# Two field couples looked up by one-hot matmuls instead of gathered, a ring of kernel chunks, and a new order of sums and transposes

## The chip, the core and the metric

The kernel runs on one core of one Trainium2 chip. The metric is the device time of one execution in microseconds (us). The engines are TensorE (PE; its weight loads are listed apart as PEld), VectorE (DVE), ScalarE (ACT), GpSimd (POOL) and the sync engine (SP), which here only issues loads. All are fed by 16 DMA engines.

## The reference

A recommendation tower over a batch of 512: 32 fields, each a row of 64 numbers looked up in a table, every pair of fields combined through its own 64x64 matrix, then three dense layers.

```python
e = jnp.stack([tbl_0[ids[:, 0]], ..., tbl_31[ids[:, 31]]], axis=1)        # 512 x 32 x 64
rows, cols = np.triu_indices(32, k=1)                                     # 496 pairs
p, q = e[:, rows, :], e[:, cols, :]
pij = jnp.einsum('bpe,dpe,bpd->bp', p, kernel, q)                         # kernel 64 x 496 x 64
z = pij @ W.T + b                                                         # 512 x 256
h = jnp.concatenate([z, dense_ctx], axis=1)
h = jnp.maximum(h @ W_top1 + b_top1, 0.0)                                 # 512
h = jnp.maximum(h @ W_top2 + b_top2, 0.0)                                 # 256
y = h @ W_top3                                                            # 512 x 1
```

The tables have 1000 to 125000 rows. Eight of them have 1000 rows, among them those of fields 0, 1, 2 and 5. All numbers are 32 bits wide.

## The kernel before

The batch is worked in two halves of 256 columns (`h` = 0, 1), the fields in 16 couples of two neighbours. A half has four kinds of work.

**Gathers.** GpSimd issues one indirect DMA for each field and each 128 rows of the batch (L297): four for a couple and half, 128 in all, couple by couple in one queue, half 0 first. They put rows of the tables into `emb`, and they start when the list of ids has been loaded (L266).

**Transposes.** TensorE turns a couple's 256 rows into `et` layout, two transposes into one memory bank `TP` (L413); ScalarE copies the bank into `et` (L309). The bank is used by one couple at a time.

**Steps.** A half has 64 steps. One step multiplies four 64x128 kernel blocks with couples in `et`: four matmuls of 256 columns, two at a time side by side in the array, as each uses 64 of its 128 rows (L430). VectorE multiplies the result with the other couples of the pair (`multiply`, L353) into one of 8 slots of `prod`. Three slots of PSUM (two banks each) hold results of steps. The kernel's blocks lie in 16 chunks of 512 KB, one for every four steps, which SP loads into `kw`: four at once, and each later one when a certain step is done. All 16 stay in `kw` and are used again in half 1.

**Sums.** After every four steps a "sums" item adds the products over the 64 rows, with eight matmuls against `sel` (L445), four side by side in strips of 32 columns, into bank `ACC`; after 32 steps ScalarE copies the bank to `pij` (L313). The dense layers of half 0 (z L457, h1 L490 and L493, h2 L501, y L509) are put between steps of half 1; those of half 1 end the kernel.

The order on TensorE, VectorE and ScalarE is one list, `PLAN`, written by `make_plan`; each engine goes through it in order and waits on counts. Before, the sums of four steps stand behind the second step after them (`SUM_LAG` 2). A couple of the first eight stands ahead of the step before the first that needs it, later ones one step earlier; couples 0 to 3 stand ahead of step 0 of each half. First uses by step: couples 0 to 2 in step 0, couple 3 in 1, 4 in 4, 5 in 6, 6 in 8, 7 in 11, 8 in 16, 9 in 20, 10 in 24.

Of the kernel before, what the change touches and what calls it, by code (L numbers as in the profile page):

```python
# [14 lines left out]
P = 128  # L15
# [14 lines left out]

QUADS = COUPLES // 4
CHUNKS = 16
CHUNK_COLS = 1024
FIRST_CHUNKS = 4
CHUNK_LEAD = 12
# [4 lines left out]
SUM_LAG = 2  # L40
PROD_SLOTS = 8
# [3 lines left out]
MLP_LOADS = 9  # L45


def half_steps():

    steps, at = [], 0
    for a in range(QUADS):
        for n in range(4 * a, 4 * a + 4):
            for b in range(a):
                steps += [("pair", n, 4 * b + 2 * part, at + 2 * part) for part in range(2)]
                at += 4
            if n % 4 >= 2:
                steps.append(("pair", n, 4 * a, at))
# [8 lines left out]
SUMS = N_STEPS // SUM_STEPS  # L68
FILLS = N_STEPS // FILL_STEPS
W_CHUNKS = 2 * FILLS  # L70


def make_plan():
# [5 lines left out]
    plan = []  # L79
    after = {}  # L80

    def due(step, *item):
        after.setdefault(step, []).append(item)

    for h in range(HALVES):
# [26 lines left out]
TP_USES = [item for item in PLAN if item[0] == "couple"]  # L112


def completes_fill(b):
    steps = SUM_STEPS * (b + 1)
    return steps % FILL_STEPS == 0


PIJ_ORDER = [item for item in PLAN if item[0] == "sums" and completes_fill(item[2])]  # L120


def fill_taken(h, f):

    last = FILL_STEPS * (f + 1) // SUM_STEPS - 1
    return PIJ_ORDER.index(("sums", h, last)) + 1
# [7 lines left out]
def kernel_block(k, i, j):  # L134

    block = k[:, pair_index(i, j), :]
    return block if i < j else block.T

# [9 lines left out]
def chunk_weights(k):  # L148
# [3 lines left out]
    for step in STEPS:  # L152
        for x, (m, n) in enumerate(groups_of(step)):
            at = (step[3] + x) * P
            for jj in range(2):
                rows = slice(jj * D, (jj + 1) * D)
                if step[0] == "diags":
                    f = 2 * (m, n)[jj]
                    if jj == 0:
                        out[rows, at + D:at + P] = kernel_block(k, f + 1, f)  # L160
                    else:
                        out[rows, at:at + D] = kernel_block(k, f, f + 1)
                else:
                    for half in range(2):
                        out[rows, at + half * D:at + (half + 1) * D] = kernel_block(k, 2 * m + half, 2 * n + jj)
# [3 lines left out]
def slot_pairs():  # L169

    rows = [PAIRS] * (W_CHUNKS * P)
    for s, step in enumerate(STEPS):
        fill, at = divmod(s, FILL_STEPS)
        for x, (m, n) in enumerate(groups_of(step)):
            for jj in range(2):
                row = (2 * fill + x) * P + STRIP * (2 * (s % 2) + jj) + 2 * (at // 2)
                if step[0] == "diags":
                    f = 2 * (m, n)[jj]
                    rows[row + 1 - jj] = pair_index(f, f + 1)
                else:  # L180
                    for half in range(2):
                        rows[row + half] = pair_index(2 * m + half, 2 * n + jj)
# [3 lines left out]
def build(nc, ids, tables, k_chunks, w_t, b_pair, w1, w1_dense, b1, w2, b2, w3, dense_t, out):  # L186
    with ExitStack() as ctx:
# [9 lines left out]
        kw = sb("kw", [P, CHUNKS * CHUNK_COLS])  # L197
        prod = sb("prod", [P, PROD_SLOTS, 2, 2 * HB])
        pij = sb("pij", [P, HALVES, W_CHUNKS, HB])
        ident = sb("ident", [P, P])  # L200
        sel = sb("sel", [P, 2 * STRIP - 2])
        w_sb = sb("w_sb", [P, W_CHUNKS, D1])
# [16 lines left out]

        ps = ctx.enter_context(nc.psum_tensor("ps", [P, 8, BATCH], F32))  # L220
        ACC, TP = 6, 7

# [10 lines left out]
        chunk_loaded = [sem(f"chunk_loaded{c}") for c in range(CHUNKS)]  # L233
# [26 lines left out]

        @block.sync
        def _(sp):
            def load_chunk(c):
                sp.dma_start(kw[:, c * CHUNK_COLS:(c + 1) * CHUNK_COLS], k_chunks[c]).then_inc(chunk_loaded[c], 16)

            sp.dma_start(ids_sb[:, :, :], ids).then_inc(ids_loaded, 16)  # L266
            for c in range(FIRST_CHUNKS):
                load_chunk(c)
            for c in range(FIRST_CHUNKS, CHUNKS):

                at = min(i for i, step in enumerate(STEPS) if step[3] + 4 > c * 8)
                sp.wait_ge(t_ready, max(at - CHUNK_LEAD, 1))
                load_chunk(c)
# [6 lines left out]
            for load in mlp_loads:  # L280
                sp.dma_start(*load).then_inc(mlp_loaded, 16)
# [5 lines left out]
        def _(pool):  # L287
# [52 lines left out]
        def _(dve):  # L340
            def multiply(h, i):
                kind, n, m, at = STEPS[i]
                s = h * N_STEPS + i
                t = banks("step", h, i)
                dve.wait_ge(t_ready, s + 1)
                if s >= PROD_SLOTS:
                    dve.wait_ge(pairs_summed, (s - PROD_SLOTS) // SUM_STEPS + 1)
# [5 lines left out]
                nc.vector.tensor_tensor(prod[:, s % PROD_SLOTS, :, :].rearrange("p j (g b) -> p j g b", b=HB),  # L353
# [5 lines left out]
            nc.vector.memset(sel[D:P, STRIP - 1:STRIP], 1.0).then_inc(sel_ready, 1)  # L359
            dense_lo_parts = ((dense_x, dense_raw, P // 2, P), (dense_w, w1d_raw, P // 4, P // 2),  # L360
# [28 lines left out]
        def _(pe):  # L389
# [15 lines left out]

            def transpose_couple(h, c):
# [10 lines left out]
            def contract(h, i):  # L417
                step = STEPS[i]
                kind, n, m, at = step
# [132 lines left out]
```

## Time and profile before

| what | value |
|---|---|
| median of three runs | 251.47 us (250.67 to 252.27) |
| the profiled execution | 251.59 us |
| its span, from the first to the last instruction | 249.8 us |
| TensorE busy | 224.9 us, 90% of the span |
| VectorE / GpSimd / ScalarE busy | 153.3 / 122.2 / 23.1 us |
| moved by DMA | 15.02 MB |
| mean granted clock of TensorE | 0.952 of full speed |

The span is what the trace covers; the execution's own time has 1.79 us more around it. Busy shares are averages over stages that differ: in the first 35 us TensorE mostly waits, later it doesn't.

### The profile page before, as it was taken

To read this page: it belongs to the slowest core of one execution; us is meant where nothing else is said; L and a number is where in the kernel's file an instruction comes from. 1 tells how busy PE (TensorE), PEld (TensorE's weight loads), DVE (VectorE), ACT (ScalarE), POOL (GpSimd) and SP (SyncE) were. 2 spreads that over 40 slices of the span, in tenths; PEclk is the share of its full clock that TensorE was granted. 3 is DMA by queue.
4 is the path that set the end of the run, shared out by engine and by line. 5 is a ranking of instruction groups with operands and counts; after the bars stand their busy time and mean duration, and the time that the engine had idled before them with its cause. 6 is when DMAs were issued, how large, how long until landed. Compare 5 with 4: busy or idle time off the path is not lost.

```text
span 249.8 us, 4139 instructions
## 1 busy us (share of the span) xinstructions
PE 224.9 (90%) x1732; PEld 140.1 (56%) x1732; DVE 153.3 (61%) x138; ACT 23.1 (9%) x53; POOL 122.2 (49%) x134
## 2 busy tenths in 40 slices
PE   6112969999999999999899999999999999999896
PEld 6001725555556656656348675666566555556484
DVE  0000555777787777878954333777887877877320
ACT  2000100000001000020121302000001000000021
POOL 5777777777777777777777777710000000000000
PEclk9655688999999999999999999999999999999999
DMA  6411133333333333851111111100000000000000
GB/s 224 159 26 26 42 98 111 110 113 111 113 110 112 113 110 113 300 173 29 21 29 26 26 29 26 26 13 0 3 1 3 0 3 0 0 3 0 3 0 0
DMA packets 8371, 15.02 MB, mean 60 GB/s; under 512 B 2977, under 2 KB 3617, under 8 KB 8354
## 3 DMA queue, kind: packets, MB, share of 16 engines
q1 hardware_dynamic: 4258, 10.56, 12.3%
q0 software_dynamic: 4096, 4.20, 8.5%
q8 instruction: 14, 0.23, 0.4%
q14 instruction: 3, 0.02, 0.0%
HBM read 14.75 MB, written 0.00 MB: 59 GB/s over the span
## 4 chain that ended last, share of the span: by engine, by line
PE 84%; POOL 9%; issue 3%; DMA 2%; ACT 1%
PE ps L430 46%; PE ps L445 24%; POOL emb L297 9%; PE ps L413 4%; PE ps L457 3%; PE ps L493 3%; PE ps L501 3%; DMA emb<-in_tbl,ids_sb 1%; DMA ids_sb<-in_ids 1%; PE ps L509 1%; PE ps L490 1%; ACT et L309 0%; ACT pij L313 0%; ACT emb L333 0%; ACT y_sb L337 0%
## 5 line engine op out<-in xcount | busy, mean ns | idle before, releaser
L353 DVE TENSOR_TENSOR prod<-ps,et 128x1024 f32<-128x1024 f32 x128 | 149.1, 1218 | 81.5 <-PE ps L430 81.4
L297 POOL DMA_INDIRECT emb<-in_tbl,ids_sb x128 | 121.5, 949 | 40.1 <-issue 38.7
L430 PE MATMUL ps<-et,kw 64*128 64x256 f32 x1024 | 125.1, 390 | 0.0
L430 PEld LDWEIGHTS ps<-et,kw 64*128 64x128 f32 x1024 | 96.3, 190 | 31.9 <-issue 21.6
L445 PE MATMUL ps<-prod,sel 128*32 128x512 f32 x512 | 63.5, 611 | 0.0
L413 PE MATMUL ps<-ident,emb 128*128 128x128 f32 x64 | 14.8, 315 | 20.3 <-DMA emb<-in_tbl,ids_sb 18.6
L445 PEld LDWEIGHTS ps<-prod,sel 128*32 128x32 f32 x512 | 13.8, 110 | 30.1 <-issue 22.0
L413 PEld LDWEIGHTS ps<-ident,emb 128*128 128x128 f32 x64 | 6.9, 148 | 36.3 <-issue 20.0
L309 ACT ACTIVATE et<-ps 128x256 f32<-128x256 f32 x32 | 12.3, 384 | 154.2 <-PE ps L413 154.2
L457 PE MATMUL ps<-pij,w_sb 128*128 128x256 f32 x32 | 7.7, 388 | 0.8 <-ACT pij L313 0.8
L493 PE MATMUL ps<-emb,w_sb 128*128 128x256 f32 x32 | 8.2, 382 | 0.0
L457 PEld LDWEIGHTS ps<-pij,w_sb 128*128 128x128 f32 x32 | 5.8, 190 | 3.0 <-issue 2.4
L501 PE MATMUL ps<-emb,w_sb 128*128 128x256 f32 x32 | 7.3, 382 | 0.0
L501 PEld LDWEIGHTS ps<-emb,w_sb 128*128 128x128 f32 x32 | 6.0, 190 | 1.1 <-issue 0.3
L313 ACT ACTIVATE pij<-ps 128x512 f32<-128x512 f32 x4 | 2.4, 597 | 42.3 <-PE ps L445 42.3
L493 PEld LDWEIGHTS ps<-emb,w_sb 128*128 128x128 f32 x32 | 5.4, 190 | 1.0 <-DVE emb L375 0.4
L465 PE MATMUL ps<-ident 128*128 128x128 f32 x20 | 4.2, 400 | 1.5 <-POOL ident L290 1.5
L465 PEld LDWEIGHTS ps<-ident 128*128 128x128 f32 x20 | 4.0, 309 | 1.5 <-POOL ident L290 1.5
L328 ACT ACTIVATE emb<-ps,b_sb 128x256 f32<-128x256 f32 x6 | 2.8, 474 | 8.4 <-PE ps L493 8.4
L375 DVE TENSOR_SCALAR emb<-ps,bp_sb 128x256 f32<-128x256 f32 x1 | 0.5, 485 | 5.1 <-PE ps L457 5.1
L490 PE MATMUL ps<-dense_x,dense_w 128*128 128x256 f32 x8 | 3.6, 446 | 0.0
L380 DVE TENSOR_SCALAR emb<-ps,b_sb 128x256 f32<-128x256 f32 x2 | 1.0, 483 | 3.3 <-PE ps L493 3.3
(21 smaller groups left out, 13.9 us busy)
## 6 DMA issues: line engine op xcount, KB each, us to landing
kw<-in_k_chunks SPq DMA_DIRECT2D x16, 512.0 KB, 3.5
emb<-in_tbl,ids_sb POOLq DMA_INDIRECT x128, 2.4
w_sb<-in_w SPq DMA_DIRECT2D x2, 512.0 KB
w_sb<-in_w_t SPq DMA_DIRECT2D x1, 512.0 KB
w1d_raw<-in_w_dense SPq DMA_DIRECT2D x1, 256.0 KB
dense_raw<-in_dense_t SPq DMA_DIRECT2D x1, 256.0 KB
ids_sb<-in_ids SPq DMA_DIRECT2D x1, 64.0 KB, 1.8
bp_sb<-in_b_pair SPq DMA_DIRECT2D x1, 1.0 KB
```

Of the source, the lines that this page charges most:

```text
L297: pool.indirect_dma_start(emb[:, bt, f * D:(f + 1) * D], None, tables[f], bass.IndirectOffsetOnAxis(ids_sb[:, f, bt:bt + 1].bitcast(U32), ...
L309: nc.scalar.activation(et[:, item[2], cols(h)], ps[:, TP, 0:HB], ACT.Copy).then_inc(tp_taken, 1)
L328: nc.scalar.activation(h1[:, m, :], banks(*item)[:, m % 2, 0:HB], ACT.Relu, bias=b1_sb[:, m:m + 1]).then_inc(h1_ready[h][m], 1)
L353: nc.vector.tensor_tensor(prod[:, s % PROD_SLOTS, :, :].rearrange("p j (g b) -> p j g b", b=HB), t.rearrange("p j (g b) -> p j g b", b=HB) ...
L413: last = nc.tensor.transpose(ps[:, TP, b * P:(b + 1) * P], emb[:, h * HBT + b, 2 * c * D:2 * (c + 1) * D], ident[:, :])
L430: last = nc.tensor.matmul(t[:, jj, x * HB:(x + 1) * HB], kw[own, (at + x) * P:(at + x + 1) * P], et[own, right, cols(h)], start=True, stop ...
L445: last = nc.tensor.matmul(ps[STRIP * (x % 4):STRIP * (x % 4 + 1), ACC, :], sel[:, STRIP - 2 - 2 * at:2 * STRIP - 2 - 2 * at], prod[:, s % ...
L457: mm = nc.tensor.matmul(banks("z_early", h)[:, m, 0:HB], w_sb[:, c, m * P:(m + 1) * P], pij[:, h, c, :], start=(first and c == chunks[0]), ...
L465: nc.tensor.matmul(ps[:, TP, 0:P], ident[:, :], ident[:, :], start=True, stop=True)
L490: nc.tensor.matmul(to, dense_w[:, m * P:(m + 1) * P], dense_x[:, cols(h)], start=True, stop=False)
L493: mm = nc.tensor.matmul(to, w1_sb[:, kk, m * P:(m + 1) * P], z[:, kk, :], start=False, stop=(kk == ZM - 1))
L501: mm = nc.tensor.matmul(banks("h2", h)[:, m, 0:HB], w2_sb[:, kk, m * P:(m + 1) * P], h1[:, kk, :], start=(kk == 0), stop=(kk == H1M - 1))
```

## The change

- Fields 0, 1, 2 and 5 become couples 0 and 1 (`FIELD_ORDER` exchanges the places of 3, 4 and 5). In half 0 these two couples are no longer gathered. Their four tables (1000 rows of 64) are loaded whole, 125 partitions of eight rows, two on SP's queue and two on ScalarE's. The ids of the half are loaded once into each of 125 partitions (`ids_all`, 512 KB written). VectorE compares all of them with the row numbers that a partition holds, eight `tensor_scalar` instructions of 125x1024 (`onehot`), and TensorE multiplies tables with the one-hot rows: for each couple eight blocks of two matmuls of 256 columns, 125 rows and 64 output columns each, side by side in the array (`look_up`). ScalarE copies the result into `et`. Half 1 is gathered as before, once the look-ups are done.
- `kw` holds eight chunks in place of 16, as a ring. SP loads the 16 chunks in each half: 32 loads. Two go out when the four tables have landed, the others when a step 16 ahead of their use is done and their slot is free. The dense layers' weights go out behind chunk 11.
- Sums stand three steps behind (`SUM_LAG` 3), with 10 slots of `prod`; in half 1 the last four steps are summed as two and two.
- Couples of half 0 below 8 stand behind the step ahead of their first use. All others stand three steps ahead of it, moved up behind a sums item if one stands at most two steps earlier. The dense layers of half 0 are put at other steps (`MLP_AT`).

```diff
...
 CHUNK_COLS = 1024
-FIRST_CHUNKS = 4
-CHUNK_LEAD = 12
+CHUNK_SLOTS = 8
+FIRST_CHUNKS = 2
...
 WARM_UPS = 10
 T_SLOTS = 3
 SUM_STEPS = 4
-SUM_LAG = 2
-PROD_SLOTS = 8
+SUM_LAG = 3
+LAST_SUMS = 2
+PROD_SLOTS = 10
 STRIP = 32
 FILL_STEPS = 32
 DENSE_STEP = 58
 MLP_LOADS = 9
+MLP_AT = (7, 10, 13, 16, 20)
+NEAR = 8
+COUPLE_LEAD = 3
...
-        for c in ((n,) if kind == "pair" and n >= 4 else range(n + 1)):
+        for c in (n,) if kind == "pair" and n >= 4 else (m, m + 1, n) if kind == "pair" else range(n + 1):
...
+    return [min(first[x] for x in range(c, COUPLES)) for c in range(COUPLES)]
...
-        base = h * N_STEPS
-        for b in range(SUMS):
-            end = base + SUM_STEPS * (b + 1) - 1
-            if h < HALVES - 1 or b < SUMS - 1:
-                due(end + SUM_LAG, "sums", h, b)
-        if h < HALVES - 1:
-            end = base + N_STEPS - 1 + SUM_LAG
-            due(end + 1, "z_early", h)
-            due(end + 1, "z_late", h)
-            due(end + 3, "h1", h, 0)
-            due(end + 4, "h1", h, 1)
-            due(end + 6, "h2", h)
-            due(end + 8, "y", h)
+        base, n = h * N_STEPS, N_STEPS
+        ends = [e for e in range(SUM_STEPS, n, SUM_STEPS) if h < last or e < n - LAST_SUMS]
+        ends += [n - LAST_SUMS] if h == last else []
+        for start, end in zip([0] + ends, ends + [n]):
+            due(base + end - 1 + SUM_LAG, "sums", h, start, end)
+        if h < last:
+            names = (("z_early", h), ("h1", h, 0), ("h1", h, 1), ("h2", h), ("y", h))
+            for at, name in zip(MLP_AT, names):
+                due(base + N_STEPS + at, *name)
+                if name[0] == "z_early":
+                    due(base + N_STEPS + at, "z_late", h)
...
-        for i in range(N_STEPS):
-            plan += [("couple", h, c) for c in range(COUPLES) if max(first[c] - (1 if c < 8 else 2), 0) == i]
-            plan.append(("step", h, i))
-            plan += after.get(h * N_STEPS + i, [])
-    last = HALVES - 1
-    plan += [("z_early", last), ("sums", last, SUMS - 1), ("z_late", last), ("h1", last, 0), ("h1", last, 1),
-             ("h2", last), ("y", last)]
+        at = -1
+        for c in range(LOOKED_UP if h == 0 else 0, COUPLES):
+
+            near = h == 0 and c < NEAR
+            at = max(h * N_STEPS + first_steps()[c] - (1 if near else COUPLE_LEAD), at)
+            behind = [k for k in range(at - 2, at + 1) if any(item[0] == "sums" for item in after.get(k, []))]
+            due(at if near or not behind else behind[-1], "couple", h, c)
+    plan = [("lookup", 0, c) for c in range(LOOKED_UP)]
...
+    for step in range(HALVES * N_STEPS):
+        plan.append(("step",) + divmod(step, N_STEPS))
+        plan += after.get(step, [])
+    end = [item for step in sorted(after) if step >= HALVES * N_STEPS for item in after[step]]
+    plan += end[:-1] + [("z_early", last), end[-1], ("z_late", last), ("h1", last, 0), ("h1", last, 1), ("h2", last),
+                        ("y", last)]
     return plan
...
+        tbl = [emb[0:LOOKUP_PARTS, HBT + f // 2, f % 2 * LOOKUP_BLOCKS * D:(f % 2 + 1) * LOOKUP_BLOCKS * D]
+               for f in range(2 * LOOKED_UP)]
+        onehot = [prod[0:LOOKUP_PARTS, c, :, :] for c in range(LOOKUP_BLOCKS)]
+        ids_all = pij[0:LOOKUP_PARTS, HALVES - 1, 0:2 * LOOKED_UP, :].bitcast(I32)
...
+        LOOKUP_BANK = (5, ACC)
...
         def _(sp):
-            def load_chunk(c):
-                sp.dma_start(kw[:, c * CHUNK_COLS:(c + 1) * CHUNK_COLS], k_chunks[c]).then_inc(chunk_loaded[c], 16)
+            def load_chunk(k):
+                slot = k % CHUNK_SLOTS
+                sp.dma_start(kw[:, slot * CHUNK_COLS:(slot + 1) * CHUNK_COLS],
+                             k_chunks[k % CHUNKS]).then_inc(chunk_loaded[slot], 16)
             sp.dma_start(ids_sb[:, :, :], ids).then_inc(ids_loaded, 16)
-            for c in range(FIRST_CHUNKS):
-                load_chunk(c)
-            for c in range(FIRST_CHUNKS, CHUNKS):
-
-                at = min(i for i, step in enumerate(STEPS) if step[3] + 4 > c * 8)
-                sp.wait_ge(t_ready, max(at - CHUNK_LEAD, 1))
-                load_chunk(c)
+            for f in (0, 2):
+                sp.dma_start(tbl[f], tables[FIELD_ORDER[f]].rearrange("(p c) d -> p (c d)", p=LOOKUP_PARTS)
+                             ).then_inc(tables_loaded[f], 16)
             mlp_loads = [
                 (w1d_raw[:, :], w1_dense), (dense_raw[:, :], dense_t),
                 (w_sb[:, :, :], w_t), (w1_sb[:, :, :], w1[0:D1, :].rearrange("(o p) m -> p o m", p=P)),
                 (w2_sb[:, :, :], w2.rearrange("(k p) m -> p k m", p=P)),
                 (bp_sb[:, :], b_pair), (b1_sb[:, :], b1), (b2_sb[:, :], b2), (w3_sb[:, :], w3),
             ]
-            for load in mlp_loads:
-                sp.dma_start(*load).then_inc(mlp_loaded, 16)
+
+            for f in range(2 * LOOKED_UP):
+                sp.wait_ge(tables_loaded[f], 16)
+            for k in range(HALVES * CHUNKS):
+                if k >= FIRST_CHUNKS:
+                    sp.wait_ge(t_ready, max(chunk_steps(k)[0] - CHUNK_LEAD, 1))
+                if k >= CHUNK_SLOTS:
+
+                    sp.wait_ge(t_ready, chunk_steps(k - CHUNK_SLOTS)[1] + 1)
+                load_chunk(k)
+                if k == MLP_LOAD_CHUNK:
+                    for load in mlp_loads:
+                        sp.dma_start(*load).then_inc(mlp_loaded, 16)
             sp.wait_ge(y_ready, HALVES)
             sp.dma_start(out.rearrange("b o -> o b"), y_sb[:, :]).then_inc(stored, 16)
             sp.wait_ge(stored, 16)
...
             pool.wait_ge(ids_loaded, 16)
             for h in range(HALVES):
-                for c in range(COUPLES):
+                if h > 0:
+
+                    pool.wait_ge(looked_up, LOOKED_UP)
+                for c in range(LOOKED_UP if h == 0 else 0, COUPLES):
                     for bt in range(h * HBT, (h + 1) * HBT):
-                        for f in (2 * c, 2 * c + 1):
+                        for x, f in enumerate(fields_of(c)):
                             pool.indirect_dma_start(
-                                emb[:, bt, f * D:(f + 1) * D], None, tables[f],
+                                emb[:, bt, (2 * c + x) * D:(2 * c + x + 1) * D], None, tables[f],
                                 bass.IndirectOffsetOnAxis(ids_sb[:, f, bt:bt + 1].bitcast(U32), 0),
                             ).then_inc(gathered[h][c], 16)
...
         def _(act):
+            act.dma_start(ids_all, ids_t.unsqueeze(0).broadcast_to([LOOKUP_PARTS, 2 * LOOKED_UP, HB])
+                          ).then_inc(lookup_ids_loaded, 16)
+            act.dma_start(row_of[:, :], row_numbers).then_inc(row_of_loaded, 16)
+            for f in (1, 3):
+                act.dma_start(tbl[f], tables[FIELD_ORDER[f]].rearrange("(p c) d -> p (c d)", p=LOOKUP_PARTS)
+                              ).then_inc(tables_loaded[f], 16)
             for item in PLAN:
                 kind, h = item[:2]
-                if kind == "couple":
-                    u = TP_USES.index(item)
-                    act.wait_ge(transposed, u + 1)
+                if kind == "lookup":
+                    act.wait_ge(looked_up, item[2] + 1)
+                    nc.scalar.activation(et[:, item[2], cols(h)], ps[:, LOOKUP_BANK[item[2]], 0:HB],
+                                         ACT.Copy).then_inc(tp_taken, 1)
+                elif kind == "couple":
+                    act.wait_ge(transposed, TP_USES.index(item) + 1 - LOOKED_UP)
                     nc.scalar.activation(et[:, item[2], cols(h)], ps[:, TP, 0:HB], ACT.Copy).then_inc(tp_taken, 1)
-                elif kind == "sums" and completes_fill(item[2]):
-                    f = (SUM_STEPS * (item[2] + 1) - 1) // FILL_STEPS
-                    act.wait_ge(pairs_summed, h * SUMS + item[2] + 1)
+                elif kind == "sums" and fill_end(item[3]):
+                    f = (item[3] - 1) // FILL_STEPS
+                    act.wait_ge(pairs_summed, SUMS.index(item) + 1)
...
+            dve.wait_ge(row_of_loaded, 16)
+            for c in range(LOOKUP_BLOCKS):
+                nc.vector.tensor_scalar(onehot[c], ids_all.rearrange("p (j f) b -> p j (f b)", j=2),
+                                        row_of[:, c:c + 1], None, ALU.is_equal).then_inc(onehot_ready, 1)
             dense_lo_parts = ((dense_x, dense_raw, P // 2, P), (dense_w, w1d_raw, P // 4, P // 2),
...
+            def look_up(m):
+                for c in range(LOOKUP_BLOCKS):
+                    pe.wait_ge(onehot_ready, c + 1)
+                    for half in range(2):
+                        f = 2 * m + half
+                        pe.wait_ge(tables_loaded[f], 16)
+                        mm = nc.tensor.matmul(ps[half * D:(half + 1) * D, LOOKUP_BANK[m], 0:HB],
+                                              tbl[f][:, c * D:(c + 1) * D], onehot[c][:, m, half * HB:(half + 1) * HB],
+                                              start=(c == 0), stop=(c == LOOKUP_BLOCKS - 1))
+                mm.then_inc(looked_up, 1)
...
             def contract(h, i):
-                step = STEPS[i]
-                kind, n, m, at = step
-                groups = groups_of(step)
-                for c in range(at // 8, (at + len(groups) - 1) // 8 + 1):
-                    pe.wait_ge(chunk_loaded[c], 16)
-                pe.wait_ge(tp_taken, TP_USES.index(("couple", h, n)) + 1)
+                kind, n, m, at = STEPS[i]
+                k = h * CHUNKS + at // 8
+                pe.wait_ge(chunk_loaded[k % CHUNK_SLOTS], 16 * (k // CHUNK_SLOTS + 1))
+                pe.wait_ge(tp_taken, TP_USES.index(("lookup" if h == 0 and n < LOOKED_UP else "couple", h, n)) + 1)
                 wait_slot("step", h, i)
                 t = banks("step", h, i)
...
```

## Rows read from the trace of the kernel before

**Rows 1.** The page's 40 slices of the span: TensorE's busy tenths and its granted clock.
```profile
PE   6112969999999999999899999999999999999896
PEclk9655688999999999999999999999999999999999
```

**Rows 2.** Timeline of the first 45 us: start us, us, engine, line, operation.
```profile
2.82 1.10 POOL L297 DMA_INDIRECT emb<-in_tbl,ids_sb  x1 [1.35 <-DMA ids_sb<-in_ids]
4.23 0.94 POOL L297 DMA_INDIRECT emb<-in_tbl,ids_sb  x1 [0.30 <-issue]
...
9.87 0.66 PE L413 MATMUL ps<-ident,emb 128*128 128x128 f32 x2 [4.14 <-DMA emb<-in_tbl,ids_sb]
...
24.23 0.69 PE L413 MATMUL ps<-ident,emb 128*128 128x128 f32 x2 [4.40 <-DMA emb<-in_tbl,ids_sb]
...
24.84 4.90 PE L430 MATMUL ps<-et,kw 64*128 64x256 f32 x24
...
34.18 0.44 PE L413 MATMUL ps<-ident,emb 128*128 128x128 f32 x2 [2.14 <-DMA emb<-in_tbl,ids_sb]
```

**Rows 3.** The chain of work that ended last, in order of time: start us, us, what.
```profile
34.62 1.06 PE ps L430 x8
35.69 3.40 PE ps L445 x16
...
45.64 3.65 PE ps L430 x32
49.29 1.85 PE ps L445 x16
51.14 0.37 PE ps L413 x2
...
68.78 1.06 PE ps L430 x8
...
70.21 2.79 PE ps L430 x24
...
122.72 0.38 PE ps L413 x2
123.11 0.02 issue
123.13 0.39 ACT et L309
123.52 0.14 issue
```

**Rows 4.** Stretches of the span: PE, PEld, DVE, ACT, POOL busy, granted clock, DMA share, GB/s.
```profile
3.00:6.00 3.00, 2.73 (x15) 2.54 (x14) 0.00 (x0) 0.00 (x0) 2.39 (x3) 1.00 1.00 371
28.00:29.00 1.00, 1.00 (x8) 0.83 (x6) 0.52 (x2) 0.00 (x0) 0.94 (x1) 0.50 0.21 33
29.00:30.00 1.00, 1.00 (x10) 0.52 (x6) 1.00 (x2) 0.00 (x0) 0.75 (x1) 0.99 0.19 33
```

**Rows 5.** The page's DMA queue of the gathers: packets, MB, share of 16 engines.
```profile
q0 software_dynamic: 4096, 4.20, 8.5%
```

**Rows 6.** Groups by line and shape, VectorE: busy us, mean ns, idle before.
```profile
L353 DVE TENSOR_TENSOR prod<-ps,et 128x1024 f32<-128x1024 f32 x128 | 149.1, 1218 | 81.5 <-PE ps L430 81.4
...
L370 DVE TENSOR_TENSOR dense_w<-w1d_raw,dense_w 32x512 fp32r<-32x512 f32 x2 | 1.4, 686 | 0.1
L380 DVE TENSOR_SCALAR emb<-ps,b_sb 128x256 f32<-128x256 f32 x2 | 1.0, 483 | 3.3 <-PE ps L493 3.3
```

**Rows 7.** Timeline around the third line-370 instruction: VectorE and GpSimd.
```profile
122.73 0.69 DVE L370 TENSOR_TENSOR dense_w<-w1d_raw,dense_w 32x512 fp32r<-32x512 f32 x1
...
123.11 1.14 POOL L297 DMA_INDIRECT emb<-in_tbl,ids_sb  x1 [0.30 <-issue]
```

**Rows 8.** Stretches of 20 us, in half 0 and in half 1.
```profile
60.00:80.00 20.00, 20.00 (x174) 11.59 (x172) 16.49 (x15) 0.77 (x2) 15.12 (x17) 1.00 0.43 129
...
180.00:200.00 20.00, 20.00 (x176) 12.55 (x174) 16.48 (x15) 1.48 (x4) 0.00 (x0) 1.00 0.00 1
```

More of the change, by code:

```diff
@@ L29 @@
 ZM, H1M, H2M = D1 // P, H1 // P, H2 // P
+FIELD_ORDER = (0, 1, 2, 5, 3, 4) + tuple(range(6, FIELDS))
+LOOKED_UP = 2
+LOOKUP_ROWS = 1000
+LOOKUP_PARTS = 125
+LOOKUP_BLOCKS = LOOKUP_ROWS // LOOKUP_PARTS
 QUADS = COUPLES // 4
@@ L54, in half_steps @@
         for n in range(4 * a, 4 * a + 4):
[L55 to L59, printed above, removed]
+            for m in list(range(0, 4 * a, 2)) + ([4 * a] if n % 4 >= 2 else []):
+                steps.append(("pair", n, m, at))
                 at += 2
@@ new lines, in make_plan @@
+    plan = [("lookup", 0, c) for c in range(LOOKED_UP)]
+    plan += [item for step in range(-4, 0) for item in after.get(step, [])]
+    for step in range(HALVES * N_STEPS):
[4 more added lines that the diff above has]
+                        ("y", last)]
@@ L111, with summed_with @@
 SLOT_USES = [item for item in PLAN if item[0] in ("step", "z_early", "h1", "h2", "y")]
[L112 to L120, printed above, removed]
+TP_USES = [item for item in PLAN if item[0] in ("lookup", "couple")]
+SUMS = [item for item in PLAN if item[0] == "sums"]
+FULL_SUMS = [item for item in SUMS if fill_end(item[3])]
+def summed_with(p):
+    h, i = divmod(p, N_STEPS)
+    return next(b for b, item in enumerate(SUMS) if item[1] == h and i < item[3]) + 1
 def fill_taken(h, f):
-    last = FILL_STEPS * (f + 1) // SUM_STEPS - 1
-    return PIJ_ORDER.index(("sums", h, last)) + 1
+    return [item[1:3] for item in FULL_SUMS].index(
+        next(item[1:3] for item in FULL_SUMS if item[1] == h and item[3] > f * FILL_STEPS)) + 1
 def pair_index(i, j):
@@ L156, in chunk_weights, with build @@
                 rows = slice(jj * D, (jj + 1) * D)
+                own = FIELD_ORDER[2 * n + jj]
                 if step[0] == "diags":
[L158 to L162, printed above, removed]
[L163 to L165 removed]
+                    own, other = fields_of((m, n)[jj])[::1 - 2 * jj]
+                    out[rows, at + (1 - jj) * D:at + (2 - jj) * D] = kernel_block(k, other, own)
+                else:
+                    for half, f in enumerate(fields_of(m)):
+                        out[rows, at + half * D:at + (half + 1) * D] = kernel_block(k, f, own)
     return out.reshape(P, CHUNKS, CHUNK_COLS).transpose(1, 0, 2)
 def slot_pairs():
[L171 to L173 removed]
+    rows = [PAIRS] * (SUM_CHUNKS * P)
+    for i, step in enumerate(STEPS):
+        fill, at = divmod(i, FILL_STEPS)
         for x, (m, n) in enumerate(groups_of(step)):
             for jj in range(2):
[L176 removed]
+                row = (2 * fill + x) * P + STRIP * (2 * (i % 2) + jj) + 2 * (at // 2)
                 if step[0] == "diags":
[L178 to L182 removed]
+                    rows[row + 1 - jj] = pair_index(*fields_of((m, n)[jj]))
+                else:
+                    for half, f in enumerate(fields_of(m)):
+                        rows[row + half] = pair_index(f, FIELD_ORDER[2 * n + jj])
     return rows
[L186 removed]
+def build(nc, ids, ids_t, row_numbers, tables, k_chunks, w_t, b_pair, w1, w1_dense, b1, w2, b2, w3, dense_t, out):
     with ExitStack() as ctx:
@@ L441, in sum_pairs @@
                     pe.wait_ge(pij_ready, fill_taken(h, f - 1) if f else fill_taken(h - 1, FILLS - 1))
-                for x in range(2 * SUM_STEPS):
-                    s = h * N_STEPS + done + x // 2
-                    at = (within + x // 2) // 2
+                for x in range(2 * (end - start)):
+                    a = start + x // 2
+                    at = a % FILL_STEPS // 2
                     last = nc.tensor.matmul(ps[STRIP * (x % 4):STRIP * (x % 4 + 1), ACC, :],
                                             sel[:, STRIP - 2 - 2 * at:2 * STRIP - 2 - 2 * at],
-                                            prod[:, s % PROD_SLOTS, x % 2, :],
+                                            prod[:, (h * N_STEPS + a) % PROD_SLOTS, x % 2, :],
@@ L448, in sum_pairs, with z_parts @@
                                             start=(at == 0), stop=(at == FILL_STEPS // 2 - 1))
                 last.then_inc(pairs_summed, 1)
-            z_order = list(range(2 * (FILLS - 1)))
-            z_last = list(range(2 * (FILLS - 1), W_CHUNKS))
-            def z_parts(h, chunks, first, last):
+            def z_parts(h, f, last):
                 for m in range(ZM):
-                    for c in chunks:
+                    for c in (2 * f, 2 * f + 1):
                         mm = nc.tensor.matmul(banks("z_early", h)[:, m, 0:HB], w_sb[:, c, m * P:(m + 1) * P],
-                                              pij[:, h, c, :], start=(first and c == chunks[0]),
-                                              stop=(last and c == chunks[-1]))
+                                              pij[:, h, c, :], start=(c == 0), stop=(c == SUM_CHUNKS - 1))
@@ L468, in _ @@
                 kind, h = item[:2]
-                if kind == "couple":
+                if kind == "lookup":
+                    look_up(item[2])
+                elif kind == "couple":
                     transpose_couple(h, item[2])
```

75 lines of the change are left out of this document (47 added, 28 removed).

## The prediction

> **What bounds the kernel now.** I read the page's slices first, then the chain of work that ended last, then the timeline of the start. The slices show two kernels in one: for some 35 us TensorE is idle in part and its clock goes up and down, after that it is busy without a break at its full clock [rows 1]. In the chain the first 34 us belong to GpSimd's gathers, nearly all the rest to TensorE, piece touching piece. The timeline shows the pace of the start: a gather's issue takes 0.94 us and 0.30 until the next, so a couple's four take 5.0 us; couple 0 is transposed at 9.87, couple 3 at 24.23, the first step follows at 24.84, and couple 5 at 34.18 is the last for which TensorE waits [rows 2]. So what the change is worth is set by three things: when the first step can start, whether gathers still hold up the steps behind it, and how much work TensorE then has.
>
> **TensorE's work after the first step.** The chain prices the pieces [rows 3]: one step alone 1.06, three 2.79, four 3.65, so a step is 0.865 and each unbroken run of steps has 0.20 on top; a sums item 1.85; a couple's two transposes 0.37; a couple that is used at once makes TensorE wait 0.02 + 0.39 + 0.14 = 0.55 for ScalarE's copy. From 34.62 to the span's end at 249.8 are 215.2 us. In them lie two losses that the change need not have: the first sums item, at half clock, took 3.40 in place of 1.85 (1.55), and couples 0 to 3 of half 1, one behind another, cost three waits of 0.55 (1.65). Without them: 212.0. The changed kernel has to do in addition, counted from its first step:
> - five steps that lie ahead of 34.62 now, 5 x 0.865 = 4.3, and the transposes of couples 3, 4 and 5, 1.1;
> - more runs. Written out, the new list has 52 runs of steps, the old one 46, of which 44 lie behind 34.62. "Behind sums" holds for 8 of the 30 couples only; most others stand one step ahead of a sums item and cut a run in two. 8 x 0.20 = 1.6;
> - waits for ScalarE. Couples 3 to 7 of half 0 now stand right ahead of the step that uses them, where they had a step in between: 5 x 0.55 = 2.75. Couples 0, 1 and 2 of half 1 still stand in a row: 2 x 0.55 = 1.1;
> - the last sums as two and two, one switch more: 0.2.
>
> Sum: 212.0 + 4.3 + 1.1 + 1.6 + 2.75 + 1.1 + 0.2 = 223.1. The span ends 223.1 us after the first step starts, if nothing else holds it up. The point of no change is a first step at 26.7.
>
> **When the first step starts.** It needs look-ups 0 and 1 and couple 2, in this order.
>
> *The loads.* Four tables (1.024 MB) and the ids for 125 partitions (0.512 MB) are 1.54 MB. At the start now 16 busy engines move 371 GB/s [rows 4], 23.2 each. Bounds: 4.1 us if all 16 carry them, 13.2 us if five do. I take five. A gather of 128 rows has 4096 / 128 = 32 packets [rows 5], two on each of 16 engines: equal shares. 125 rows can be shared equally by five engines at most, 25 rows each. The Trainium skill says so outright in "DMA: Bandwidth & Descriptors", section "Why a DMA increments its semaphore by 16 and not by 1": a load from SP's or ScalarE's queue uses the largest number of engines up to 16 that divides its slowest dimension. By it the loads take the upper price, without it the lower; no run here shows it yet, as all loads have 128 rows. Data flows from about 2.5 (the ids had landed by 2.82). SP's tables 0 and 2 and ScalarE's ids go side by side, 1.02 MB at 116 GB/s: to 11.3; table 1 lands at 13.5, table 3 at 15.7.
>
> *The compares.* Eight, on VectorE, each 1024 numbers a partition. From 512 columns (686 ns) to 1024 (1218 ns) an instruction grows by 1.04 ns a column; the `tensor_scalar` of 256 at 483 ns would grow to 1.28 us: the upper bound [rows 6]. The lower is line 370, which reads two operands of 512 from SBUF, 1024 numbers, in 0.69. The compare's operand lies in SBUF, as line 370's do, and not in PSUM, as line 353's and 380's: I take 0.69, and 11.3 + 8 x 0.69 = 16.8 for the last. The Trainium skill, "VectorE: DVE Perf Modes", section "The perf-mode tier table (the rule you actually need)", gives 32-bit `tensor_scalar` in SBUF two numbers a cycle; by its 1227 ns for 2048 eight compares would be some 5 us, an estimate. No row here has that form.
>
> *The look-ups.* 16 pairs of matmuls side by side, 256 columns each. Four steps hold eight such pairs, (3.65 - 0.20) / 8 = 0.43 a pair at full clock, so 0.86 at half. TensorE has idled since its warm-up; the clock rose 4.8 us after it last began from idle (24.23 to 29.0) [rows 4]. Bounds: 6.9 us (full clock throughout) to 13.8 (half); I take 4.8 us at half (5.6 pairs), then 10.4 x 0.43 = 4.5, 9.3 in all. From table 1's landing: 13.5 + 9.3 = 22.8. Couple 0's last pair comes near 19.5, so neither the compares nor table 3 hold it up. Couple 2's transposes and copy, 0.92: the first step starts at 23.7.
>
> **The gathers.** Couple 2 takes the place of couple 0 in GpSimd's queue, and so on: couple 7 lands where 5 did, at 34.2, couple 8 at 39.2. Couple 8 now stands behind step 13; from the first step to there TensorE has 14 x 0.865 + 7 x 0.20 + 2 x 1.85 + 5 x 0.37 + 2.75 = 21.8 us. With a first step at 23.7 it is asked for at 45.5 and has been there for 6.3. The gathers alone would allow an end at 39.2 + 223.1 - 21.8 = 240.5. The compares may slow GpSimd: a gather issue that began 0.38 into a line-370 instruction took 1.14 in place of 0.95 [rows 7]. Bounds for all eight: 0 and 8 x 0.69 = 5.5, inside the slack.
>
> **Parts at nothing.** The ring adds 8.2 MB of chunk loads, mostly in half 1. Each is issued 16 steps, over 20 us, ahead; TensorE doesn't mind the traffic: 174 matmul records in 20 us while 129 GB/s come in, 176 while 1 does [rows 8]. The lead is the cover; if a chunk were late, the steps behind it would wait for 0.51 MB at 371 GB/s, 1.4 us, and the load's latency, each time. SP's waits stand in its own queue: behind the tables' waits only chunks are queued, behind chunk 11 the dense weights, nine issues, then chunk 12, used 16 steps later. GpSimd's wait ahead of half 1's gathers is over before it is reached. Sums at lag 3 and ten slots: VectorE needs 1.22 a step against TensorE's (3.65 + 1.85) / 4 = 1.38, and TensorE doesn't wait for it now; bounds 0 on both sides, as no gap stands in the chain to be removed.
>
> **Sum.** 23.7 + 223.1 = 246.8 span; with the 1.79 around it 248.6, against 251.59 of the profiled execution (the median of 251.47 is the same within the runs' spread). Gain 1.2%; about 1% is what a measurement here can tell from no change.
>
> **Rivals.**
> - *Sixteen engines carry the loads* (22%). For: nothing in the trace splits a load otherwise. Against: 125. Table 1 is there at 5.9, the look-ups end at 15.2, the first step comes at 16.1; then the gathers bound, 240.5, plus what the compares take from GpSimd (0 to 5.5, I take 2): 244.3, between 242.3 and 247.8.
> - *The compares are long, on five engines* (20%): the other side. At 1.28 each, by their own rate or because GpSimd's gathers and VectorE hold each other up, the last ends at 21.6, couple 0 by 22.1 to 22.5, and couple 1's eight pairs, which stand behind, at 25.5 (full clock) to 29.4 (half). First step at 26.4 to 30.3: 251.3 to 255.2. For: the only `tensor_scalar` rows point to 1.28. Slower by over 1% once the first step starts after 29.1, that is if TensorE, fed a pair each 1.28, keeps half clock through couple 1.
> - *Long compares, sixteen engines* (7%): last compare 15.6, first step 20.4 to 24.3, 245.3 to 249.2.
> - *That it doesn't do what it says*: for the transposes this is certain from the list and is in the sum (1.6 us).
>
> **How the numbers follow.** Forecast 46%, its own range 246.5 to 250.5 (clock bounds 6.9 to 13.8 on the look-ups); rivals 22, 20 and 7; 5% for what I don't see. The range of 243 to 253.5 leaves out the lower part of the first rival (some 6%), the upper part of the second (8%) and half of the unseen. Faster by over 1% (below 249.0): 0.28 + 0.22 + 0.01 + 0.06, near 0.57; within 1%: 0.17 + 0.13 + 0.02, 0.32; slower: 0.11.
>
> **What the changed profile would show.** Tables landing near 13.5 and 15.7 at a DMA share of some 0.3; compares of 0.69 ending near 17; the first step near 23.7; five waits of 0.55 in couples 3 to 7; no wait for gathers behind the first step; 52 runs; no wait for chunks in half 1. Wrong would be: a first step before 20 or after 27, TensorE waiting for a gather, or a step or sums item of another price.

## The result, and the profile after

The changed kernel takes 250.16 us (median; 249.68 to 251.62) against 251.59 (the median of 20 executions of the kernel before): a ratio of 0.995 (0.993 to 0.997). The forecast was 248.6: the direction held, but the gain is 1.43 us in place of 3.0, less than half of the one forecast, and lies within 1%. The profiled execution took 250.1 us, its span is 248.1; the spans of all 20 executions lie between 247.7 and 249.0, with a median of 248.1.

The page's slices, TensorE busy and granted clock, against [rows 1]:

```profile
PE   6178899999999999999999999999999999999896
PEclk9659999999999999999999999999999999999999
```

TensorE idles in part up to the fifth slice; in the kernel before this lasted to the sixth, and the clock was below full up to the seventh. The long waits that are left lie in the first 25 us. The timeline there, against [rows 2] (start us, us, engine, line, operation):

```profile
5.05 1.10 POOL L354 DMA_INDIRECT emb<-in_tbl,ids_sb  x1 [3.58 <-DMA ids_sb<-in_ids]
...
10.44 5.40 DVE L429 TENSOR_SCALAR prod<-pij,row_of 125x1024 f32<-125x1024 int32 x8 [9.27 <-DMA row_of<-in_row_numbers]
...
11.61 1.05 POOL L354 DMA_INDIRECT emb<-in_tbl,ids_sb  x1 [0.31 <-issue]
...
14.07 9.11 PE L483 MATMUL ps<-prod,emb 125*64 125x256 f32 x62 [1.70 <-DMA emb<-in_tbl]
...
24.73 1.13 PE L511 MATMUL ps<-et,kw 64*128 64x256 f32 x8 [0.56 <-ACT et L375]
```

The first step starts at 24.73, hardly earlier than the 24.84 of before, but behind it TensorE waits for no gather. Stretches of the start, columns as in [rows 4]:

```profile
4.00:5.00 1.00, 1.00 (x9) 1.00 (x8) 0.00 (x0) 0.00 (x0) 0.00 (x0) 1.00 0.33 125
...
17.00:18.00 1.00, 1.00 (x7) 0.65 (x5) 0.00 (x0) 0.00 (x0) 0.89 (x1) 0.50 0.90 229
18.00:19.00 1.00, 1.00 (x12) 0.84 (x10) 0.00 (x0) 0.00 (x0) 0.80 (x1) 0.93 1.03 402
```

The loads keep a third of the DMA engines busy and bring 125 GB/s. The look-ups run at 1.2 GHz (a granted clock of 0.50) until just behind 18 us; TensorE's warm-up matmuls had ended at 5.4. The chain of work, in order of time, against [rows 3]:

```profile
1.63 12.40 DMA emb<-in_tbl
14.03 0.04 issue
14.07 9.12 PE ps L483 x62
23.20 0.02 issue
23.22 0.39 ACT et L371
23.61 0.14 issue
23.75 0.42 PE ps L495 x2
24.17 0.02 issue
24.20 0.39 ACT et L375
24.59 0.14 issue
24.73 1.13 PE ps L511 x8
...
32.54 0.37 PE ps L495 x2
32.91 0.52 issue
33.43 1.13 PE ps L511 x8
...
50.12 2.79 PE ps L511 x24
52.91 0.37 PE ps L495 x2
53.28 1.06 PE ps L511 x8
```

It begins with the load of table 1, goes through the look-ups, and then is TensorE with ScalarE's copies in between (0.52 of "issue" ahead of a step that uses its couple at once). The last three lines show a cut, as the text calls it from here on: transposes that stand one step ahead of a sums item and part a run of four steps in two.

### The profile page after: what moved, and what is told of

Same layout as the page of the kernel before. It is cut to its first block, busy times and chain, and to the rows that moved or that the text cites. A ratio compares the mean times of both kernels' runs of the same rounds, so it can differ in the third digit from the quotient of the medians.

```text
span 248.1 us, 4323 instructions
## 1 busy us (share of the span) xinstructions
PE 231.1 (93%) x1792; PEld 144.6 (58%) x1792; DVE 158.6 (64%) x146; ACT 23.2 (9%) x53; POOL 115.0 (46%) x126
## 4 chain that ended last, share of the span: by engine, by line
PE 91%; DMA 5%; ACT 1%; issue 1%; ACTq 0%
PE ps L511 49%; PE ps L525 24%; DMA emb<-in_tbl 5%; PE ps L495 4%; PE ps L483 4%; PE ps L534 3%; PE ps L570 3%; PE ps L578 3%; PE ps L586 1%; ACT et L375 1%; PE ps L567 1%; ACT pij L379 0%; ACTq L361 0%; ACT emb L399 0%; ACT et L371 0%
## 5 line engine op out<-in xcount | busy, mean ns | idle before, releaser
L354 POOL DMA_INDIRECT emb<-in_tbl,ids_sb x120 | 114.3, 953 | 39.8 <-issue 36.3
L525 PE MATMUL ps<-prod,sel 128*32 128x512 f32 x512 | 61.8, 598 | 0.0
L525 PEld LDWEIGHTS ps<-prod,sel 128*32 128x32 f32 x512 | 13.2, 109 | 29.5 <-issue 23.2
L375 ACT ACTIVATE et<-ps 128x256 f32<-128x256 f32 x30 | 11.5, 385 | 137.1 <-PE ps L495 137.1
L483 PE MATMUL ps<-prod,emb 125*64 125x256 f32 x64 | 10.2, 463 | 7.6 <-DVE prod L429 5.9
L495 PEld LDWEIGHTS ps<-ident,emb 128*128 128x128 f32 x60 | 6.1, 140 | 16.3 <-issue 16.2
L495 PE MATMUL ps<-ident,emb 128*128 128x128 f32 x60 | 13.0, 298 | 1.7 <-ACT et L375 1.1
L483 PEld LDWEIGHTS ps<-prod,emb 125*64 125x64 f32 x64 | 7.0, 169 | 10.5 <-issue 6.0
L429 DVE TENSOR_SCALAR prod<-pij,row_of 125x1024 f32<-125x1024 int32 x8 | 5.4, 745 | 9.3 <-DMA row_of<-in_row_numbers 9.3
```

The lines of the kernel that those rows point to most:

```text
L354: pool.indirect_dma_start(emb[:, bt, (2 * c + x) * D:(2 * c + x + 1) * D], None, tables[f], bass.IndirectOffsetOnAxis(ids_sb[:, f, bt:bt + ...
L429: nc.vector.tensor_scalar(onehot[c], ids_all.rearrange("p (j f) b -> p j (f b)", j=2), row_of[:, c:c + 1], None, ALU.is_equal).then_inc(on ...
L483: mm = nc.tensor.matmul(ps[half * D:(half + 1) * D, LOOKUP_BANK[m], 0:HB], tbl[f][:, c * D:(c + 1) * D], onehot[c][:, m, half * HB:(half + ...
L495: last = nc.tensor.transpose(ps[:, TP, b * P:(b + 1) * P], emb[:, h * HBT + b, 2 * c * D:2 * (c + 1) * D], ident[:, :])
L525: last = nc.tensor.matmul(ps[STRIP * (x % 4):STRIP * (x % 4 + 1), ACC, :], sel[:, STRIP - 2 - 2 * at:2 * STRIP - 2 - 2 * at], prod[:, (h * ...
```

## The experiments

"First step" is the start of step 0 in the run's timeline, "rest" the span without it; in the changed kernel they are 24.73 and 223.37. Span, first step and rest are those of the one profiled execution; "all spans" has the median and the range of the run's executions. The profiled one is the fastest of six with the split loads and the slowest of six in the best run. Ratios are of the times, to the kernel before.

| run | span | first step | rest | all spans | median | ratio (interval) |
|---|---|---|---|---|---|---|
| changed kernel | 248.1 | 24.73 | 223.4 | 248.1 (247.7 to 249.0) | 250.16 | 0.995 (0.993 to 0.997) |
| no look-ups | 250.8 | 20.36 | 230.4 | 251.1 (250.8 to 252.7) | 252.93 | 1.008 (1.004 to 1.011) |
| loads split 112 + 13 | 244.5 | 20.38 | 224.1 | 246.3 (244.5 to 247.7) | 248.82 | 0.989 (0.986 to 0.993) |
| 46 warm-ups | 246.6 | 23.20 | 223.4 | 246.6 (246.3 to 246.8) | 248.52 | 0.988 (0.986 to 0.989) |
| couple 2 first | 247.8 | 24.40 | 223.4 | 247.8 (247.3 to 248.1) | 249.79 | 0.992 (0.989 to 0.995) |
| near couples one step up | 246.1 | 25.17 | 220.9 | 245.9 (245.7 to 246.5) | 248.01 | 0.988 (0.984 to 0.991) |
| the same, chunk lead 8 | 245.2 | 25.32 | 219.9 | 245.2 (245.0 to 245.7) | 247.45 | 0.983 (0.978 to 0.987) |
| transposes behind sums | 247.0 | 24.33 | 222.7 | 247.1 (246.6 to 248.4) | 249.52 | 0.993 (0.990 to 0.996) |
| lag 2, eight slots | 250.4 | 25.55 | 224.9 | 249.8 (247.4 to 250.4) | 251.88 | 0.998 (0.995 to 1.001) |
| 16 resident chunks | 247.4 | 24.01 | 223.4 | 248.1 (247.4 to 248.6) | 250.44 | 0.995 (0.992 to 0.999) |
| several edits | 243.9 | 19.75 | 224.2 | 244.9 (243.9 to 247.3) | 246.68 | 0.984 (0.979 to 0.989) |
| the best one | 244.4 | 20.80 | 223.6 | 243.7 (242.0 to 244.4) | 245.53 | 0.974 (0.970 to 0.978) |

**No look-ups**, to price them apart from the rest of the change.

```diff
-LOOKED_UP = 2
+LOOKED_UP = 0      # and their loads, compares and the wait for them taken out
```

> All of the change but the look-ups: couples 0 and 1 are gathered as the others, no tables, ids or compares are loaded or made, and GpSimd starts at 2.8 us. Theory (the look-ups take the gathers off the path, and cost a late first step): the gather of couple 8 lands at 49.2 and is waited for, span 250.8; so the look-ups are worth 2.7 here. Rival (the look-ups cost as much as they save): 248.1 or less.

The span is 250.8, as the theory had it: in this kernel the look-ups are worth 2.7 us of it (3.0 by the medians), and the rest of the change by itself makes the kernel slower than before, by 1.0 us of span and 0.4 to 1.1% of the time. That the number was met to 0.1 is partly luck, as the way there was another: the last wait for a gather is couple 5's (columns as in the timeline), not couple 8's, which comes just in time. Ahead of it steps ran at half speed, 2.08 for one and 5.12 for three in place of 1.13 and 2.86; this trace's clock row reads 1.00 there, so it doesn't show that the clock was the reason.

```profile
20.36 2.08 PE L493 MATMUL ps<-et,kw 64*128 64x256 f32 x8 [0.56 <-ACT et L362]
...
35.12 0.44 PE L477 MATMUL ps<-ident,emb 128*128 128x128 f32 x2 [0.68 <-DMA emb<-in_tbl,ids_sb]
```

**Loads split in two**, to test the count of DMA engines.

```diff
+LOAD_ROWS = ((0, 112), (112, LOOKUP_PARTS))
-                sp.dma_start(tbl[f], tables[FIELD_ORDER[f]].rearrange("(p c) d -> p (c d)", p=LOOKUP_PARTS)
-                             ).then_inc(tables_loaded[f], 16)
+                for lo, hi in LOAD_ROWS:
+                    sp.dma_start(tbl[f][lo:hi, :], tables[FIELD_ORDER[f]].rearrange(
+                        "(p c) d -> p (c d)", p=LOOKUP_PARTS)[lo:hi, :]).then_inc(tables_loaded[f], 16)
```

> Only the loads are cut: every table and the ids for the compares go out as rows 0 to 111 and rows 112 to 124, two DMAs in place of one. Theory (125 rows use five of 16 engines, and the loads set the first step): the 1.54 MB flow at some 370 GB/s and are there near 7 us instead of 15.7; the look-ups end near 16, the first step starts near 17 instead of 24.7; then the gathers of couples 7 and 8 are what TensorE waits for, and the span is 242 (240.5 to 243.7). Rival (rows of 2 KB, or 125 reads of the same 4 KB of ids, set the rate, not the count of engines): the DMA share rises but not the rate, nothing moves, 248.1.

Stretches of its start, the columns as above:

```profile
4.00:6.00 2.00, 1.44 (x11) 1.25 (x9) 0.00 (x0) 1.17 (x1) 1.70 (x2) 1.00 0.96 269
...
10.00:12.00 2.00, 2.00 (x12) 1.41 (x10) 2.00 (x4) 0.00 (x0) 1.39 (x3) 0.50 0.81 281
...
14.00:16.00 2.00, 2.00 (x18) 1.55 (x16) 0.00 (x0) 0.38 (x1) 1.39 (x3) 0.80 0.06 16
```

and its timeline:

```profile
8.77 10.07 PE L487 MATMUL ps<-prod,emb 125*64 125x256 f32 x62 [0.67 <-DMA emb<-in_tbl]
...
20.38 1.14 PE L515 MATMUL ps<-et,kw 64*128 64x256 f32 x8 [0.56 <-ACT et L379]
...
28.84 0.44 PE L499 MATMUL ps<-ident,emb 128*128 128x128 f32 x2 [0.64 <-DMA emb<-in_tbl,ids_sb]
```

The DMA share goes from 0.33 to 0.96: 125 rows kept five engines' worth busy, the same rows as 112 and 13 all 16. They bring 269 GB/s, not 371, which is 17 for each engine where five brought 25; the reason is not shown. So the look-ups start at 8.77; and as they begin at 1.2 GHz and stay there until some way behind 14, they take 10.07. In the profiled execution the first step is 4.35 earlier and the span 3.6 lower; by the medians of all executions it is 1.8 lower, and what parts them is not shown. TensorE then waits 0.64 for couple 5's gather, which landed 5.62 after its issue in this run's chain. The theory of five engines holds; its rate and the clock were put too favourably.

**46 warm-ups**, to test the clock in the look-ups (`WARM_UPS = 46`).

> 46 warm-up matmuls in place of 10, so that TensorE is busy from 1.5 us until shortly before table 1 has landed. Theory (most of the look-ups run at half clock as TensorE has idled): the 16 pairs take 6.9 us in place of 9.1, the first step starts 2.2 earlier, nothing behind it takes that back: span 245.8. Rival (the compares, weight loads or table 3 pace the look-ups): 9 us as before, span 248.1.

```profile
14.52 7.13 PE L483 MATMUL ps<-prod,emb 125*64 125x256 f32 x64
...
23.20 1.13 PE L511 MATMUL ps<-et,kw 64*128 64x256 f32 x8 [0.57 <-ACT et L375]
```

The look-ups take 7.13 in place of 9.12, 0.45 a pair, near the 0.43 of full clock; they begin 0.45 later, as the last warm-ups stand ahead of them. The first step is 1.53 earlier and the rest the same: nothing behind it takes that back. The theory holds; its size was 0.7 too large.

**Couple 2 first.**

```diff
-    plan = [("lookup", 0, c) for c in range(LOOKED_UP)]
+    plan = [("couple", 0, LOOKED_UP)] + [("lookup", 0, c) for c in range(LOOKED_UP)]
```

> Couple 2 of half 0 is transposed ahead of the two look-ups in place of behind them, nothing else. Theory (behind the look-ups its transposes wait for ScalarE's copy of look-up 1, 0.55, and then take 0.42 themselves): the first step starts 0.97 earlier, 23.8, and the span is 247.1. Rival (the first step waits for something else, a chunk or VectorE): 248.1.

A third of it came, 0.3 us, which is no more than executions of one kernel differ by. Couple 2's gather lands only at 14.31, 5.24 us from its issue, while the loads are in flight, and the look-ups now queue behind it. The chain:

```profile
9.07 5.24 DMA emb<-in_tbl,ids_sb
...
14.44 0.66 PE ps L496 x2
15.10 8.75 PE ps L484 x64
23.85 0.02 issue
23.87 0.39 ACT et L372
24.27 0.14 issue
24.40 1.13 PE ps L514 x8
```

From the look-ups' end to the first step it is 0.55 in place of 1.53 (23.20 to 24.73), as the theory had it; but the look-ups start a microsecond later.

**Near couples one step up, and with fewer chunks at once.**

```diff
-            at = max(h * N_STEPS + first_steps()[c] - (1 if near else COUPLE_LEAD), at)
+            at = max(h * N_STEPS + first_steps()[c] - (2 if near else COUPLE_LEAD), at)
```

> Only couples 3 to 7 of half 0 move one step up, so that a step stands between their transposes and their first use. Theory (each of the five waits for ScalarE's copy costs 0.52 to 0.55): 2.65 us less, one run of steps less (0.2), span 245.3. Rival (the waits only take the place of waits for gathers that come later): TensorE waits for DMA instead, span 247.5 to 248.1.

The span falls by 2.0 of the 2.85 forecast. The rest is lost to one wait of 1.04: a gather of couple 6 landed 6.17 us after its issue. (The first step starts later, at 25.17, as couple 3's transposes now stand ahead of it.) The chain, and the stretch in it:

```profile
29.31 6.17 DMA emb<-in_tbl,ids_sb
35.48 0.04 issue
35.52 0.44 PE ps L495 x2
```

```profile
32.00:34.00 2.00, 2.00 (x22) 0.62 (x20) 2.00 (x3) 0.00 (x0) 1.69 (x2) 1.00 0.98 384
```

Three chunks go out together behind step 0, and from 28 to 34 us the DMA engines are 86 to 98% busy. So the next run has `CHUNK_LEAD = 8` in addition:

> The run with couples 3 to 7 one step up, and in addition the chunks behind the first two go out 8 steps ahead of their use in place of 16, so not three at once behind step 0. Theory (three chunks at once held the gather of couple 6 up: 6.2 us from issue to landing there): it lands after 2.5 us, TensorE waits for no gather, span 245.3. Rival (gathers come late by themselves): 246.1 as without this edit.

```profile
34.55 0.44 PE L495 MATMUL ps<-ident,emb 128*128 128x128 f32 x2
```

It came out so: couple 6 is transposed at 34.55 with no wait, and the span is 245.2. From 28 to 34 us the DMA engines are now 31 to 69% busy. So the first run's rival was true for 0.9 us, and the chunks that go out together are its cause.

**Transposes really behind sums.**

```diff
-            behind = [k for k in range(at - 2, at + 1) if any(item[0] == "sums" for item in after.get(k, []))]
+            behind = [k for k in range(at - 3, at + 1) if any(item[0] == "sums" for item in after.get(k, []))]
```

> Only the window in which a transpose looks for a sums item is widened from two steps to three. The list then has 40 runs of steps in place of 52, nearly all transposes directly behind sums; couples 7 and 8 of half 0, 3 and 4, 5 and 6 of half 1 stand in a row and wait for the copy of the one ahead. Theory (each cut costs 0.20): 12 x 0.20 = 2.4 less, two to three waits of 0.55 more, span 246.8. Rival (a cut costs nothing, the 0.20 belongs to the transposes): 249.2.

The rest shrinks by 0.7 where 1.3 was expected. Twelve cuts at 0.20 are 2.4 less; couple 8's wait only takes the place of couple 7's, couple 4 of half 1 waits 0.55, and couple 6 of half 1 meets the copy of the sums bank on ScalarE and waits 1.04. Together that is 0.8 less, so the cuts are gone at about their price:

```profile
125.71 1.90 PE ps L525 x16
127.61 0.02 issue
127.63 0.60 ACT pij L379
128.23 0.28 ACT et L375
128.51 0.14 issue
128.65 0.41 PE ps L495 x2
```

**Lag 2, eight slots** (`SUM_LAG = 2`, `PROD_SLOTS = 8`).

> Sums two steps behind and eight slots of products, as in the kernel before; the rest as changed. With this lag the list has 43 runs of steps in place of 52, as the transposes' rule then finds a sums item; four couples stand in a row at the half's border and two behind (two waits of 0.55 more). Theory (the lag and the slots are worth nothing by themselves, cuts 0.20 each): 9 x 0.20 = 1.8 less, 1.1 more, span 247.4, and no wait of TensorE for VectorE. Rival (the lag of three saves waits for VectorE's products): gaps ahead of sums items, 32 of some 0.1 to 0.3, span over 250.

By the profiled execution this is a miss: the rest grew by 1.5. Neither theory's reason is in the trace; TensorE doesn't wait for VectorE's products. Four steps at the border of the halves took 5.34 in place of 3.65, at 1.2 GHz in part (a granted clock of 0.64, then 0.50), behind four couples in a row with three waits; in the kernel before the clock stayed at 1.00 behind the same waits [rows 3].

```profile
122.06 5.34 PE ps L511 x32
```

```profile
122.00:123.00 1.00, 1.00 (x7) 0.88 (x8) 0.00 (x0) 0.38 (x1) 0.73 (x1) 0.64 0.15 33
```

With 1.69 for that, 0.5 for the sums bank's copy as above, 1.1 for the waits and -1.8 for the cuts the sum is +1.5. The run's twelve executions bear this out: seven, the profiled one among them, have spans of 249.8 to 250.4 at a mean granted clock of 0.973, the other five 247.4 to 247.8 at 0.979 or more, where 247.4 was forecast. So lag and slots by themselves come out near nothing. No trace of the five was kept, and the groups lie 2.4 apart, so the fall of the clock (1.69) is not shown to be all that parts them.

**16 resident chunks** (loaded once, `PROD_SLOTS = 8`).

> The chunks stay in 16 slots and are loaded once, as before, with eight slots of products (for room); the rest as changed. Theory (the ring's second loads and the two extra slots hide behind TensorE): 248.1, within 0.4. Rival (8 MB more on the DMA engines slow gathers, copies or TensorE): 247 or less.

The span is 0.7 lower, all of it ahead of the first step (24.01: the clock rose before 17 us in the look-ups, which took 8.60), and the median of all spans is the same, 248.1. The rest is the same to 0.05 us: the ring and the two extra slots cost nothing there.

**Several edits, and the best one.** The first has the split loads, 26 warm-ups, near couples two steps ahead, `FIRST_CHUNKS = 5` and the shorter lead below. In the best one the chunk lead is 8 with two chunks first, there are 30 warm-ups, and ScalarE's loads wait until GpSimd's ids have landed (`act.wait_ge(ids_loaded, 16)`).

```diff
-COUPLE_LEAD = 3
+COUPLE_LEAD = 2
```

> Four edits at once: loads as 112 and 13 rows, 26 warm-ups, transposes two steps ahead of their use (which puts most of them directly behind sums: 42 runs of steps) and five chunks in place of two right behind the tables. Theory (the prices add up until the gathers bound): first step near 17.2, then TensorE waits for couples 5 to 7; couple 7's gather lands near 35.8 and 206.6 us of work stand behind it: span 242.4. Rival (the edits hide one another): no better than the loads alone, 244.5.

> Loads as 112 and 13 rows behind the gathers' own ids, 30 warm-ups, transposes two steps ahead (42 runs of steps), chunks 8 steps ahead. Theory (the gathers' pace is what is left): GpSimd starts at 2.8, couple 7 lands near 35.4 and 206.6 us of work stand behind it, span 242.0. Rival (falls of the clock in the gathers' gaps, or the loads' bursts, take that back): 243.9 as in the run with the four edits before.

The first came to 243.9 (a median of 244.9): TensorE waits for couples 3, 5 and 7, 4.9 us in all, and the clock falls once, to 0.50 from 29 to 31 us. In the second GpSimd starts at 2.89, and couple 7 alone is waited for at length; it lands at 35.59. In the profiled execution the granted clock is 0.50 from 36 us, behind that wait:

```profile
35.64 0.44 PE L500 MATMUL ps<-ident,emb 128*128 128x128 f32 x2 [2.37 <-DMA emb<-in_tbl,ids_sb]
36.00 2.08 PE L516 MATMUL ps<-et,kw 64*128 64x256 f32 x8
```

Step and sums there take 1.6 us more than at full clock. One of its six executions had the span that was forecast, 242.0, at a mean granted clock of 0.999; the others had 243.6 to 244.4 at 0.993. That the clock alone parts them is not shown, as only one trace was kept. Its median of 245.53 is the best here, 2.6% under the kernel before; the gathers' pace is what bounds its start.

## Where the prediction failed, and where it held

- *The first step* is the step that failed: the term was mis-sized, 23.7 forecast and 24.73 measured. ScalarE's copy of look-up 1, which couple 2's transposes wait for, was left out of the sum: 0.55 in the chain, and still 0.55 between the look-ups and step 0 in the run with couple 2 first. Table 1 landed at 14.03 in place of 13.5 (+0.5); why it came later is not shown. The look-ups took 9.12 from there, 9.3 forecast (-0.2). Couple 2 took 0.98 in place of 0.92. Together +1.0.
- *TensorE's work after it*: 223.1 forecast, 223.4 measured. Runs, cuts and the five waits for ScalarE stand in the chain at their prices. The 0.3 is there too: six runs of steps behind waits took 0.07 more each (2.86 for three steps in place of 2.79), and four of the waits 0.03 less.
- These two make 1.3 us of span; the time around it was 2.0 in place of 1.79. A gain of 3.0 that is the difference of terms of 10 leaves no room for 1.5 of error: that is why more than half of it was missing. The time came within 1% of the kernel before, to which the prediction gave 0.32, not faster by more, to which it gave 0.57.
- *Five engines*: right. A share of 0.33 and 125 GB/s are 5/16 of the engines at some 25 each. The Trainium skill's rule ("DMA: Bandwidth & Descriptors", section "Why a DMA increments its semaphore by 16 and not by 1") agrees with this and with the run that splits the rows into 112 and 13, where the share is 0.96. No run tried other row counts or a split that the rule would leave at five engines. The first rival fell.
- *The compares*: 5.40 for eight, 0.675 each; 0.69 was taken. The second and third rival, which had 1.28, fell.
- *The gathers*: GpSimd began at 5.05, not 2.82, as its ids, 64 KB, landed after 4.0 us among the loads in place of 1.8; with ScalarE's loads held back until then (the best run) it began at 2.89. The slack forecast, 6.3, took that: no gather is waited for. The prediction left this delay out, and it was luck that it cost nothing.
- *Parts at nothing*: the ring and the slots held (16 resident chunks). For the lag it is argued, from a sum and from five executions without a trace.
- *Not what it says*: held. The list has 52 runs, the cuts stand in the trace, and undoing twelve of them shortened the rest. It has ten transposes directly behind sums, not eight; the sum goes by the runs and isn't touched.
- *The forecast's own range*, 246.5 to 250.5, doesn't follow from its terms: 6.9 to 13.8 us for the look-ups in place of 9.3 give 246.2 to 253.1.

## What to carry to other kernels

Price the edits that come along with the main one: here the look-ups won 2.7 us, and the rest of the change lost 1.0. Couples placed right ahead of the step that uses them cost more than that: one step up, with fewer chunks at once, is 2.9 us of span. A load's row count can decide how many DMA engines carry it (a share of 0.33 for 125 rows, 0.96 for 112 and 13), and an edit that takes gathers off the path can make its own loads the path. When a forecast gain is the small difference of a removed wait and an added chain, follow every copy and landing of that chain: the one copy that was left out is 0.55 us, where the whole gain is 1.43.

## What the runs showed that was not expected

A small load suffers beside large ones. The 64 KB of ids took 4.0 us beside the five-engine loads and 2.96 beside the split ones, in place of 1.8. A gather of 32 KB took 5.24 beside the former, and 5.62 and 6.17 beside chunks, in place of 2.4. While the compares ran back to back, GpSimd's gather issues took 1.02 to 1.11 in place of 0.94. The Trainium skill, "SBUF — State Buffer", section "Who interferes with whom", says that VectorE in a two-port mode and GpSimd block each other for the whole instruction. No run shows in which mode the compares ran; the price here was 0.08 to 0.17 an issue. The clock fell behind three waits of 0.55 in the profiled execution of lag 2, and not in the profiled ones of the kernel before, of the several edits and of the best run, which have the same waits at the border: such a row of waits is a risk of some 1.7 us, not a fixed price.
